# An adaptive-norm transformer block with four experts: the experts' last products go in the order 0, 1, 3, 2, and only expert 2's wait for the last unit's activation

### What is the reference?

```
logits = xf @ gate_w.T                      # 4 experts, the 2 best are kept
wts    = the two best softmax weights, normalised; 0 for the other experts
o0 = gelu(xf @ e0_up.T) @ e0_down.T
o1 = silu(xf @ e1_w1.T) * (xf @ e1_w2.T) @ e1_down.T
o2 = gelu(gelu(gelu(xf @ e2_l1.T) @ e2_l2.T) @ e2_l3.T) @ e2_l4.T
o3 = gelu(gelu(xf @ e3_down.T) @ e3_up.T) @ e3_out.T
moe = wts[:,0:1]*o0 + wts[:,1:2]*o1 + wts[:,2:3]*o2 + wts[:,3:4]*o3
```

### Which lines change?

`down(b)` takes the experts in the order 0, 1, 3, 2 in both token tiles. At its start it waits for `u_act` to reach `7 b + 6` instead of `7 b + 7`, and the wait for `7 b + 7` stands ahead of expert 2's first product of the first tile. The other waits at its start (`h1_ready`, `res_part`, and `lg_ready` for batch 0) stay. Results go to the same places in PSUM.

```diff
             def down(b):
                 pe.wait_ge(s["h1_ready"], b + 1)
-                pe.wait_ge(s["u_act"], 7 * b + 7)
+                pe.wait_ge(s["u_act"], 7 * b + 6)
 
                 pe.wait_ge(s["res_part"], T * E * b)
                 for t in range(T):
-                    for i, h in enumerate((h0, h1, h2c, h3b)):
+                    for i, h in ((0, h0), (1, h1), (3, h3b), (2, h2c)):
+                        if t == 0 and i == 2:
+                            pe.wait_ge(s["u_act"], 7 * b + 7)
                         for k in range(2):
                             w = W_DN + (2 * i + k) * DN
                             last = mm(oa[:, 512 * t + DN * i:512 * t + DN * (i + 1)], h[:, k, P * t:P * (t + 1)], wb[:, w:w + DN],
                                       start=(k == 0), stop=(k == 1))
                     last.then_inc(s["down_done"], 1)
```

### Where does the old version spend its time?

The page is one execution under the profiler, slowest core; times in us unless marked ns, Lnnn a source line. Parts: engine busy times, 40 slices in busy tenths (PEclk is TensorE's granted clock), DMA queues, the critical chain, the costliest instruction groups (busy, mean ns, idle before and its releaser), DMA issues.

```text
span 284.2 us, 4855 instructions
## 1 busy us (share of the span) xinstructions
PE 219.1 (77%) x1906; PEld 150.6 (53%) x1906; DVE 160.8 (57%) x335; ACT 128.5 (45%) x175; POOL 74.1 (26%) x77
## 2 busy tenths in 40 slices
PE   0387987788988899885924697878985997788983
PEld 0244454424444644642724484556663885777973
DVE  1888699372552682582474878858515145842313
ACT  0206695882744254250350427976576340524230
POOL 4516589910005026039006022000003011000000
PEclk9999999999999999997995899999999999999997
DMA  6800090000052060150060000000000000000000
GB/s 199 374 1 0 7 287 11 0 1 2 0 128 42 25 145 0 41 127 2 18 144 7 0 0 2 0 2 0 1 2 0 2 0 0 1 21 18 0 18 18
DMA packets 10067, 11.73 MB, mean 41 GB/s; under 512 B 928, under 2 KB 9648, under 8 KB 9792
## 3 DMA queue, kind: packets, MB, share of 16 engines
q1 hardware_dynamic: 10048, 11.47, 14.3%
HBM read 10.38 MB, written 1.09 MB: 40 GB/s over the span
## 4 chain that ended last, share of the span: by engine, by line
PE 53%; DVE 25%; ACT 11%; POOL 4%; issue 4%; DMA 2%; POOLq 0%; DVEq 0%; SPq 0%; ACTq 0%
PE banks L1516 11%; PE banks L1272 8%; PE banks L1239 5%; DVE probs L888 5%; PE banks L1300 4%; PE banks L1551 3%; PE banks L1167 3%; PE banks L1421 3%; PE banks L1371 2%; ACT probs L546 2%; PE banks L1292 2%; DMA rows<-in_rows 2%; PE banks L1399 2%; PE banks L1322 2%; ACT probs L585 2%
## 5 line engine op out<-in xcount | busy, mean ns | idle before, releaser
L888 DVE TENSOR_TENSOR probs<-probs,eb 128x1024 f32<-128x1024 f32 x24 | 29.7, 1251 | 31.9 <-ACT probs L546 31.9
L585 ACT ACTIVATE probs<-banks,shift 128x1024 f32<-128x1024 f32 x24 | 26.4, 1116 | 24.6 <-PE banks L1403 24.6
L1272 PE MATMUL banks<-probs,kvt 128*64 128x512 f32 (+1 forms) x128 | 24.9, 522 | 8.5 <-DVE probs L888 8.3
L546 ACT ACTIVATE probs<-banks,key_shift 128x1024 f32<-128x1024 f32 x24 | 25.9, 1112 | 12.0 <-PE banks L1239 11.5
L1239 PE MATMUL banks<-qt,kT 64*128 64x512 f32 x96 | 25.3, 628 | 2.6 <-ACT probs L546 2.1
L360 POOL TENSOR_TENSOR qin<-qss,minus_half 128x16 f32<-128x16 f32 x8 | 23.1, 2904 | 7.9 <-DVE qss L727 7.7
L1272 PEld LDWEIGHTS banks<-probs,kvt 128*64 128x64 f32 x128 | 8.2, 144 | 22.1 <-DVE probs L888 12.2
L1371 PE MATMUL banks<-ident_bf,parts 128*128 128x128 bf16 x128 | 10.1, 242 | 11.8 <-DVE parts L961 9.3
L1117 DVE SCALAR_TENSOR_TENSOR x<-banks,ga,x 128x96 f32 (+1 forms) x32 | 10.2, 318 | 15.4 <-PE banks L1551 11.4
L1167 PE MATMUL banks<-wa,on 128*128 128x512 f32 x32 | 17.3, 667 | 1.2 <-DVE spread L733 1.2
L389 POOL TENSOR_TENSOR o_raw<-o_raw,spread 128x2048 f32<-128x2048 f32 x2 | 9.1, 4540 | 30.4 <-DMA spread<-softmax_inverse_sums 30.4
(11 more groups left out here) (214 smaller groups left out, 442.3 us busy)
## 6 DMA issues: line engine op xcount, KB each, us to landing
spread<-softmax_inverse_sums SPq DMA_DIRECT2D x16, 256.0 KB, 5.9
eb<-bias_table SPq DMA_DIRECT2D x4, 512.0 KB, 6.2
wb<-in_wb SPq DMA_DIRECT2D x1, 1842.0 KB, 10.9
wa<-in_wa SPq DMA_DIRECT2D x1, 1160.0 KB, 7.4
x<-in_x SPq DMA_DIRECT2D x1, 512.0 KB, 4.1
softmax_inverse_sums<-zin SPq DMA_DIRECT2D x4, 128.0 KB, 1.7
out<-x SPq DMA_DIRECT2D x4, 128.0 KB, 1.8
rows<-in_rows SPq DMA_DIRECT2D x1, 456.0 KB, 6.0
```

What stands on the lines that cost most here:

```text
L546: nc_.activation(pb[c], sc[:, 1024 * (c % 2):1024 * (c % 2 + 1)], ACT.Exp, bias=key_shift[:, b, k:k + 1]).then_inc(s["exp_done"], 1)
L585: nc_.activation(pb[c], sc[:, 1024 * SLOT[c]:1024 * (SLOT[c] + 1)], ACT.Exp, bias=shift2[:, 3:4]).then_inc(s["exp2_done"], 1)
L888: v.tensor_tensor(p, p, w, ALU.mult).then_inc(s["mult_done"], 1)
L1272: last = mm(out, vn[:, b, part], rhs, start=(part == 0), stop=(part == 2))
```

### What were the times without the change?

| | |
|---|---|
| median of three runs | 287.77 us (284.63 to 288.17) |
| the profiled execution, its own time | 285.92 us |
| its span in the trace | 284.2 us |
| mean granted TensorE clock | 0.971 of full speed |
| TensorE busy (matmuls) | 219.1 us, 77% of the span |
| VectorE busy | 160.8 us, 57% |
| ScalarE busy | 128.5 us, 45% |
| GpSimd busy | 74.1 us, 26% |

### Faster or slower?

The edit saved 0.7% of the run time.

The changed kernel's median is 284.69 us (281.5 to 286.63, 22 runs), that of the kernel before 286.03 us (22 runs: one of 563.94 us, the others 284.51 to 289.72). The medians are 1.34 us apart. The ratio is 0.993, with a 95% interval of 0.9901 to 0.9959: 2.0 us less (1.2 to 2.8), within the 2% of no change. Slow runs, more than 1.5% above the quickest of their kernel, are left out of the ratio on both sides; the changed kernel's own profile is such an execution (286.63 us, a span of 284.9, mean clock 0.939), so I read batches 2 and 3 from it, which ran at full clock, and batch 1 from a profile of the same kernel taken a second time.

What follows compares the result with a forecast made beforehand. TensorE's own work was taken to bound the kernel, interrupted once per batch by a wait for ScalarE's activation. Terms 0 + 0.51 + 0.93 + 0.93 = 2.37 us took 287.77 to 285.4 us, range 282.4 to 287.9 us.

Steps and rivals of the forecast that it cites:

- Batches 2 and 3: Head of the last products: the stream no longer stops for unit 7's activation, 0.93 us gained in each batch.
- a small extra: Rival of more than the sum, chance 0.06: in batches 2 and 3 the 0.07 us slow first group goes too.
- The register instruction and the second wait: Moved wait inside the last products: taken to cost 0, with a short refill of 0.19 us a batch as alternative.
- Batch 1: Head of the last products: late h1 becomes the next wait, so 0.51 us gained of a possible 0.94.
- the term for the further register instruction: Batch 1's head: 0.04 us for one more register instruction behind h1's wait, added to 0.12 us of issue.
- Batch 0: 0.61 us gained at the head, given back whole ahead of line 1502, where idle time grows to 1.50 us: 0.
- The sum: All batches: 0 + 0.51 + 0.93 + 0.93 = 2.37 us gained.
- The clock: Rival, chance 0.02: longer idle time ahead of line 1502 lowers the clock over batch 1, + 5.1 us, result 290.5 us.
- a sign of being wrong: Behind batch 0: a fall of the clock there would show the forecast wrong.
- My argument against it: At 184 to 187 us TensorE was busy for 0.63 of 3 us and the clock stayed at 1.00.

Runs made afterwards that it cites:

- Expert 2 in second place: Changed kernel with expert order 0, 2, 1, 3, so two products precede the moved wait instead of six; 0.9 to 1.1 us above the changed kernel at the same clock.
- the table's first and fifth rows: All runs by clock group: the kernel before unchanged (87 runs, mean 286.49 us) and the changed kernel (40 runs, mean 284.03 us).
- the order alone: Kernel before with expert order 0, 1, 3, 2 and all waits left at the head; ratio 1.0018 to the kernel before.
- batches 1 to 3 alone: Changed kernel, but batch 0 keeps the wait for the last unit at its head; ratios 0.989 and 0.9892 to the kernel before.
- batch 0 alone: Kernel before with the wait for the last unit moved in batch 0 only, order 0, 1, 3, 2; ratio 0.9986 to the kernel before.

### Why was the prediction right?

*Batches 2 and 3.* The step held to a hundredth: 0.93 us at each head, nothing at the moved wait. What I had put among the rivals as a small extra, that the slow first group after a stop goes as well, came true at 0.10 us a batch instead of 0.07, so that these two batches gave 2.06 us and not 1.86.

*The register instruction and the second wait.* I took 0, and the row that holds them is as long as the one without. The Trainium skill, "Advanced Engine Details and Errata", section Sequencer Loop, says that other engine instructions can be read and queued while a control instruction executes. The trace fits it, now also for products of 96 columns (1.06 us with it and without). Expert 2 in second place shows the other side: when the wait itself isn't met, TensorE stops behind the products in front of it, there for 0.43 us.

*Batch 1.* `h1` took over as forecast, with 0.32 us of idle time where I said 0.2 to 0.4. The gain was 0.46 instead of 0.51 us: from release to first product it was 0.22 us and not 0.16; the term for the further register instruction, 0.04 us, was too small by 0.06, if it is that instruction. The releaser is another engine too, and the 0.12 us came from ScalarE; VectorE's other releases, without a register instruction, took 0.15 us ahead of line 1502 (`xc` ends at 234.66 + 1.75 = 236.41 in the kernel before, the turns start at 236.56) and 0.06 us ahead of line 1506. Moving `h1`'s wait as well brought the other half.

*Batch 0.* The 0.61 us at its head were given back in the pause ahead of line 1502, which became 1.57 us where I said 1.50. My 0 for the time in the trace was right. What I did not foresee is that the pause changes which clock groups the runs fall into.

*The sum.* 2.50 us are to be seen in the traces against 2.37 forecast. At the same clock the runs agree: the changed kernel's groups lie 2.7, 2.4 and 2.8 us below those of the kernel before, and the means of all runs in the table's first and fifth rows, 286.49 and 284.03 us, 2.46 us apart. The ratio of the result is smaller, 2.0 us, but its interval reaches 2.8 us, so a loss of 0.5 us isn't shown.

*The clock.* I had named a sign of being wrong, that the clock falls behind batch 0, and by its words it came: all three profiles of the changed kernel have a low stretch there. The sign was badly chosen, since the order alone and the second profile of batches 1 to 3 alone have one behind the old pause of 0.89 us. I had priced the fall at 5.1 us, as long as the low stretch after an idle time of 6.64 us, and given it 0.02. No profile has so long a stretch there, the longest was about 6.8 us, and the changed kernel is quicker in each of the three groups that both kernels have. My argument against it, that the clock stayed at 1.00 from 184 to 187 us in a much emptier stretch, failed: in the profile of batch 0 alone the clock at that place, far ahead of anything the change touches, is 0.80 and 0.63:

```profile
183.00:186.00 3.00, 0.90 (x4) 0.73 (x5) 2.90 (x7) 2.40 (x3) 0.00 (x0) 0.80 0.00 0
186.00:189.00 3.00, 3.00 (x38) 1.60 (x35) 0.93 (x2) 1.31 (x2) 0.00 (x0) 0.63 0.02 5
```

One profile had shown one draw of something that differs from run to run. The Trainium skill, "TensorE: Matmul & The Clock Gate", section HAM oscillation, says that gaps between bursts can bring the lower clock. The groups fit it in so far as a pause longer by 0.68 us changes how often each mean clock comes up; no trace shows it happen.

*The time.* 285.4 us was forecast from a median of three runs of 287.77 us; with 22 runs the median of before is 286.03 us. Two of those three runs, 288.17 and 287.77 us, have times that only the groups of lower clock have in the table. So the base was 1.74 us too high, and the medians of 22 runs moved by 1.34 us where I said 2.37, 1.03 less; the two errors partly cancel, which left the forecast 0.7 us above the measured 284.69. That it came so near is in part luck; that the mechanism is right is read from the traces.

### What carries over to other kernels?

A wait that ends last costs what the independent work in front of it doesn't cover. Order the consumers by when their inputs come, put each wait directly ahead of its first consumer, and then look for the wait that was second: here it took half of one batch's gain. Where a change makes an engine reach a later wait sooner and gives the time back there, leave that part out: it gained nothing here, and the longer pause of TensorE changed how the runs spread over the clock groups.

### What did the runs show of the hardware?

The kernel before ran in 283.99 to 285.43 us at the highest mean clock and in 285.96 to 288.23 us in the 0.95 group, 2.7 us apart in the median, which is more than the change is worth; so two kernels are better compared group by group than by medians of few runs. A low stretch costs by where it lies, not by its length alone: behind line 1502 some 3.4 us at 1.2 GHz (a mean of 0.58 and of 0.85 over two stretches of 3 us in the changed kernel's second profile) cost nothing, since TensorE would have waited for ScalarE there, and some 6.8 us put unit 3 off by 1.15 us, as in its third profile (240.05 to 246.18, 6.13 us instead of 4.98), of which 0.83 us were left at the last group, since `h1` was then no longer late:

```profile
240.00:243.00 3.00, 2.95 (x11) 2.77 (x12) 0.84 (x6) 0.00 (x0) 0.00 (x0) 0.50 0.00 0
243.00:246.00 3.00, 3.00 (x8) 2.28 (x8) 2.33 (x11) 2.32 (x4) 0.00 (x0) 0.50 0.01 3
246.00:249.00 3.00, 3.00 (x13) 2.58 (x13) 2.65 (x11) 1.26 (x3) 0.00 (x0) 0.89 0.00 0
```
